# Preparation of a graph kernel: counts on two engines, source ranks in eight looped segments, target ranks only in a branch, an edge's words in one row

### What does this kernel compute?

```
h = relu(layernorm(x));  x += segment_sum((h @ W)[dst] * edge_weight[:, None], src) + b
h = relu(layernorm(x));  x += h + z_in[in_deg] + z_out[out_deg] + sigmoid(...) + sigmoid(...) \
                              + segment_sum(edge_attr_128 @ W_sum + b_sum, src)
h = relu(layernorm(x));  x += attention(h, src, dst, edge_weight)       # softmax over the edges of a target
h = relu(layernorm(x));  x += gru(segment_sum(h[src] + relvectors[edge_type_16], dst), h)
```

### Which lines change?

Counts of the source blocks: VectorE counts blocks 27 to 48 by comparison as before; ScalarE, for the 27 others, sums the signs of (edge of block − block number) over the columns, and VectorE takes half the differences. The source ranks are made by a hardware loop over eight segments of 98 columns, through a tile `pos_seg` that is copied from and to the rank tile in each. The target ranks leave VectorE's program; a branch of GpSimd, taken only where the targets aren't sorted, makes them (it isn't taken here). The four target arrays become one, `by_dst`, with four fp32 words per edge in a row, written from the tile `meta`; a window chunk is one gather, TensorE turns it straight from the gathered tile, and the casts on VectorE fall away. One-hot vectors are made for eight columns by one instruction, and all in-degree products precede the windows. The last partition's records are loaded with a shift, by two transfers a half turn in place of three. The first normalised pair moves from turn 12 to 16, the store of H0 from turn 40 to 43.

```diff
-    SEG = STEPS // 4
-    FIRST_PAIR = 12
-    STORE_TURN = 40
+    SEG = STEPS // 8
+    SEGS = STEPS // SEG
+    BY_ACT = 27
+    FIRST_PAIR = 16
+    STORE_TURN = 43
...
@@ sync
-                for n, name in (("src", "src"), ("dst", "dst"), ("wgt", "edge_weight"), ("typ", "edge_type_16")):
-                    sp.dma_start(by_dst[n][0:EDGES, :].rearrange("(a b) o -> a (b o)", a=32),
-                                 A[name].rearrange("(a b) -> a b", a=32)).then_inc(dst_copied, 16)
+                sp.wait_ge(meta_ready, META + 1)
+                for a, b in ((0, FULL), (FULL, EP - 1)):
+                    sp.dma_start(by_dst[a * STEPS:b * STEPS, :].rearrange("(p t) w -> p t w", t=STEPS),
+                                 meta[a:b, :, :]).then_inc(dst_copied, 16)
+                sp.dma_start(by_dst[(EP - 1) * STEPS:EDGES, :].rearrange("(p t) w -> p t w", p=1),
+                             meta[EP - 1:EP, 0:LAST_STEPS, :]).then_inc(dst_copied, 16)
...
                     if last:
-                        sp.dma_start(rec[EP - 1:EP, ks, 0:ED], rows[2][:, steps, :]).then_inc(rec_loaded[h], 16)
+                        shifted = bass.ds(turn * 2 * HALF + (h * HALF + SPARE), HALF)
+                        sp.dma_start(rec[FULL:EP, ks, 0:ED], rows[2][:, shifted, :]).then_inc(rec_loaded[h], 16)
@@ gpsimd
-                gp.wait_ge(ranked_steps, 2 * STEPS)
...
                 for ch in range(CHUNKS):
                     if ch >= 2:
-                        gp.wait_ge(win_cast, ch - 1)
-                    for n, name in enumerate(("src", "dst", "wgt", "typ")):
-                        w = windows[:, ch % 2, n, :]
-                        if name == "wgt":
-                            w = w.bitcast(F32)
-                        gp.indirect_dma_start(out=w, out_offset=None, in_=by_dst[name][0:EDGES + P, :],
-                                              in_offset=bass.IndirectOffsetOnAxis(ap=start_i["dst"][:, ch:ch + 1], axis=0)
-                                              ).then_inc(win_loaded[ch % 2], 16)
+                        gp.wait_ge(win_turned, ch - 1)
+                    gp.indirect_dma_start(out=windows[:, ch % 2, :, :].rearrange("p t w -> p (t w)"), out_offset=None,
+                                          in_=by_dst[0:EDGES + P, :],
+                                          in_offset=bass.IndirectOffsetOnAxis(ap=start_i["dst"][:, ch:ch + 1], axis=0)
+                                          ).then_inc(win_loaded[ch % 2], 16)
@@ scalar
+                def sign_sum(i, k, opening, g):
+                    if not opening or k >= 2:
+                        ac.wait_ge(act_counted, i - 1)
+                    nc.scalar.activation(junk[:, k % 2, :], hi[:], ACT.Sign, bias=edge[:, bass.ds(i + 1, 1)], scale=-1.0,
+                                         accum_out=signs[:, bass.ds(i + 1, 1)]).then_inc(act_counted, 1)
+
+                in_turns(ac, BY_ACT, 2, (0, sign_sum))
@@ tensor
+                    for h in range(2):
+                        pe.wait_ge(hot_ready, turn * 2 + h + 1)
+                        for k in range(8):
+                            nc.tensor.matmul(p_deg[:], oh_lo[:, h, k, :], oh_hi[:, h, k, :], start=opening and h == 0 and k == 0,
+                                             stop=True, skip_group_check=True).then_inc(hot_used, 1)
@@ vector
-                    in_turns(ve, BLOCKS, SB, (0, count_block))
+                    in_turns(ve, BLOCKS - low, SB, (0, count_block))
+                    ve.wait_ge(block_counted, before + BLOCKS - low)
+                    if side == "src":
+                        ve.wait_ge(act_counted, BY_ACT)
+                        d.link(nc.vector.tensor_tensor(cnt[:, 0:BY_ACT], signs[:, 1:BY_ACT + 1], signs[:, 0:BY_ACT], ALU.subtract))
+                        d.link(nc.vector.tensor_scalar(cnt[:, 0:BY_ACT], cnt[:, 0:BY_ACT], 0.5, None, ALU.mult))
...
-                    for seg in range(STEPS // SEG):
-                        cols = slice(seg * SEG, (seg + 1) * SEG)
-                        n = (nth * (STEPS // SEG) + seg) * BLOCKS
+                def place_segments():
+                    ve.nop().then_inc(placed, 1)
+                    with ve.Fori(0, SEGS) as seg:
+                        cols = bass.ds(seg * SEG, SEG)
+                        n = seg * BLOCKS
+                        nc.vector.tensor_copy(pos_seg[:], pos["src"][:, cols]).then_inc(seg_moved, 1)
...
-                            own_wait(ve, placed, i + n)
-                            nc.vector.copy_predicated(pos[side][:, cols], eq[:, k, :], cum_seg[:, k, :]).then_inc(placed, 1)
+                            if opening and k == 0:
+                                ve.wait_ge(seg_moved, seg * 2 + 1)
+                            own_wait(ve, placed, i + (n + 1))
+                            nc.vector.copy_predicated(pos_seg[:], eq[:, k, :], cum_seg[:, k, :]).then_inc(placed, 1)
...
+                        nc.vector.tensor_copy(pos["src"][:, cols], pos_seg[:]).then_inc(seg_moved, 1)
+                        own_wait(ve, seg_moved, seg * 2 + 2)
                         ve.nop().then_inc(ranked_steps, SEG)
...
+                        for out, field, w in ((oh_hi, hi_d, BLOCKS), (oh_lo, lo_d, P)):
+                            last = nc.vector.tensor_tensor(
+                                out[:, h, :, :], iota_b[:, 0:w].rearrange("p (a n) -> p a n", a=1).broadcast_to([EP, 8, w]),
+                                field[:, steps].rearrange("p (k b) -> p k b", b=1).broadcast_to([EP, 8, w]), ALU.is_equal)
```

More of the change, by code:

```diff
@@ L49 @@
 NW = D + ED + 1
+META = 4
+TYP_M, SRC_M, DST_M, WGT_M = range(META)
 DW = D + 16
@@ L198, in build @@
         src_records = dram("src_records", (EDGES + P + SPARE, REC))
-        by_dst = {n: dram(f"by_dst_{n}", (EDGES + P + SPARE, 1), F32 if n == "wgt" else I32)
-                  for n in ("src", "dst", "wgt", "typ")}
+        by_dst = dram("by_dst", (EDGES + P + SPARE, META))
         table_rows = {n: dram(f"table_{n}", (TABLE, 1), I32) for n in ("sb", "ss", "db")}
@@ L243, in prepare @@
     WIN_TURN, WIN_APART = 34, 2
-    STORE_TURN = 40
-    HOT_TURNS = STEPS // (8 * CHUNKS)
-    assert HOT_TURNS * 8 * CHUNKS == STEPS and WIN_TURN + (CHUNKS - 1) * WIN_APART < REC_TURNS
+    STORE_TURN = 43
+    HOT_TURNS = STEPS // 16
+    assert HOT_TURNS * 16 == STEPS and SEGS * SEG == STEPS and WIN_TURN + (CHUNKS - 1) * WIN_APART < REC_TURNS
     LOADS_SRC, LOADS_REST = 3 * 16, (3 * 3 + 2) * 16
@@ L257, in prepare @@
         hi_d = sb(ctx, "hi_d", [EP, STEPS], BF16)
-        lo_d = sb(ctx, "lo_d", [EP, STEPS])
+        lo_d = sb(ctx, "lo_d", [EP, STEPS], BF16)
         eq = sb(ctx, "eq", [EP, SB, SEG], U16)
@@ L262, in prepare @@
         cum = sb(ctx, "cum", [EP, STEPS])
+        pos_seg = sb(ctx, "pos_seg", [EP, SEG])
+        edge = sb(ctx, "edge", [P, BLOCKS])
+        signs = sb(ctx, "signs", [EP, BY_ACT + 1])
+        this_block, this_base = sb(ctx, "this_block", [EP, 1]), sb(ctx, "this_base", [EP, 1])
         ones_row = sb(ctx, "ones_row", [EP, SEG], BF16)
-        meta = sb(ctx, "meta", [EP, STEPS, 4])
+        meta = sb(ctx, "meta", [EP, STEPS, META])
         rec = sb(ctx, "rec", [EP, 2 * HALF, REC])
         pos_slot = sb(ctx, "pos_slot", [EP, 2 * HALF], I32)
-        word_slot = sb(ctx, "word_slot", [EP, 4, 4], I32)
+        word_slot = sb(ctx, "word_slot", [EP, 4, META])
         pos_one = sb(ctx, "pos_one", [EP, 4], I32)
         tail = sb(ctx, "tail", [P, REC])
-        tail_i = sb(ctx, "tail_i", [P, 2], I32)
+        tail_d = sb(ctx, "tail_d", [P, META])
         iota_i = sb(ctx, "iota_i", [P, P], I32)
@@ L280, in prepare @@
         first = sb(ctx, "first", [P, BLOCKS])
-        base = sb(ctx, "base", [EP, BLOCKS])
+        base = sb(ctx, "base", [EP, BLOCKS + 1])
         nt_i = sb(ctx, "nt_i", [P, BLOCKS], I32)
@@ L302, in prepare @@
         nmr = sb(ctx, "nmr", [P, BLOCKS])
-        oh_lo = sb(ctx, "oh_lo", [EP, 8, P], BF16)
-        oh_hi = sb(ctx, "oh_hi", [EP, 8, BLOCKS], BF16)
+        oh_lo = sb(ctx, "oh_lo", [EP, 2, 8, P], BF16)
+        oh_hi = sb(ctx, "oh_hi", [EP, 2, 8, BLOCKS], BF16)
         pair = sb(ctx, "pair", [EP - 1, 2], I32)
@@ L334, in prepare @@
         win_loaded = [sem(f"win_loaded{k}") for k in range(2)]
[L335 removed]
+        win_turned = sem("win_turned")
         win_out = sem("win_out")
@@ L342, in prepare @@
         spare_set, spare_placed = sem("spare_set"), sem("spare_placed")
+        hi_ready, act_counted, seg_moved = sem("hi_ready"), sem("act_counted"), sem("seg_moved")
+        dst_ranked = sem("dst_ranked")
         def load_grid(sp, t, ap, done):
@@ L366, in _ @@
                 rows = [attr[a * STEPS:b * STEPS, :].rearrange("(p t) d -> p t d", t=STEPS) for a, b in ((0, FULL), (FULL, EP - 1))]
-                rows.append(attr[(EP - 1) * STEPS:EDGES, :].rearrange("(p t) d -> p t d", p=1))
+                rows.append(attr[EDGES - (EP - FULL) * STEPS:EDGES, :].rearrange("(p t) d -> p t d", t=STEPS))
```

(157 more changed lines are left out.)

18 lines of the change are left out of this document (5 added, 13 removed).

### What does the profiler show before the change?

How to read it: one execution, slowest core, us unless ns; L and a number is a source line. 1 busy time by engine, 2 the same in 40 slices (tenths; PEclk the granted TensorE clock), 3 DMA queues, 4 the chain that set the end, 5 groups by cost and what they waited for, 6 DMA issues and landing times. The chain is left out here.

```text
span 5358.0 us, 106965 instructions
## 1 busy us (share of the span) xinstructions
PE 3563.8 (67%) x16542; PEld 2646.4 (49%) x16543; DVE 3934.9 (73%) x14051; ACT 1764.5 (33%) x6299; POOL 3684.0 (69%) x4313
## 2 busy tenths in 40 slices
PE   0000013535777777777789999999899687888887
PEld 0000001214555555545578888888799344445554
DVE  9949944757888887745588888888678666666665
ACT  0000000002333333233367777777666111111111
POOL 1777777775777777757666666666467777767774
PEclk9999999999999999978799999999999799988888
DMA  3333335534555555633233333333312343333332
GB/s 92 100 95 99 95 98 97 143 96 126 158 158 158 158 158 158 149 91 94 87 97 94 95 94 94 94 94 94 86 59 64 108 115 110 106 106 105 105 106 78
DMA packets 455299, 577.76 MB, mean 108 GB/s; under 512 B 82395, under 2 KB 357969, under 8 KB 455138
## 3 DMA queue, kind: packets, MB, share of 16 engines
q0 software_dynamic: 150496, 395.04, 25.7%
q1 hardware_dynamic: 304705, 181.71, 13.5%
HBM read 491.28 MB, written 86.76 MB: 108 GB/s over the span
## 5 line engine op out<-in xcount | busy, mean ns | idle before, releaser
L1333 POOL DMA_INDIRECT a_row<-h_rows,a_idx x832 | 787.0, 946 | 370.8 <-PE a_p_s L1459 191.0
L444 POOL DMA_INDIRECT src_records<-rec,pos_slot x784 | 791.5, 1010 | 356.8 <-issue 246.4
L1949 POOL DMA_INDIRECT r_row<-h_rows,r_idx x832 | 804.3, 967 | 316.7 <-issue 159.9
L826 POOL DMA_INDIRECT s_row<-h_rows,s_idx x832 | 793.8, 954 | 295.9 <-ACT s_idx L817 192.1
L838 PE MATMUL s_sums<-s_row,s_hotw 128*128 128x256 f32 x1664 | 582.9, 432 | 383.9 <-DMA s_row<-h_rows,s_idx 214.9
L1990 PE MATMUL r_p_s<-r_row,r_hot 128*128 128x272 f32 x1664 | 617.0, 485 | 226.8 <-DVE r_row L2124 207.9
L1436 PE MATMUL a_p_q<-nodes,a_hotT 128*128 x1664 | 570.0, 424 | 55.7 <-DVE a_score L1503 55.1
L1990 PEld LDWEIGHTS r_p_s<-r_row,r_hot 128*128 128x128 f32 x1664 | 344.8, 227 | 514.2 <-DVE r_row L2124 232.5
L864 DVE TENSOR_TENSOR nodes<-nodes,s_sums 128x385 f32 x832 | 461.9, 555 | 160.0 <-PE s_sums L839 136.7
L838 PEld LDWEIGHTS s_sums<-s_row,s_hotw 128*128 128x128 f32 x1664 | 251.4, 190 | 535.6 <-issue 377.7
L1459 PE MATMUL a_p_s<-a_row,a_masked 128*128 128x257 f32 x1664 | 497.0, 380 | 1.8 <-DVE sums L1540 1.1
(11 more groups left out here) (311 smaller groups left out, 8469.2 us busy)
## 6 DMA issues: line engine op xcount, KB each, us to landing
s_rec<-src_records SPq DMA_DIRECT2D x832, 66.0 KB, 1.9
rec<-in_edge_attr SPq DMA_DIRECT2D x98, 448.0 KB
s_row<-h_rows,s_idx POOLq DMA_INDIRECT x832
a_row<-h_rows,a_idx POOLq DMA_INDIRECT x832, 2.8
r_row<-h_rows,r_idx POOLq DMA_INDIRECT x832, 2.8
src_records<-rec,pos_slot POOLq DMA_INDIRECT x784
h_rows<-H SPq DMA_DIRECT2D x1, 6272.0 KB
x_rows<-nodes SPq DMA_DIRECT2D x49, 128.0 KB, 1.9
```

The lines of the kernel that those rows point to most:

```text
L444: gp.indirect_dma_start(out=src_records, out_offset=bass.IndirectOffsetOnAxis(ap=pos_slot[:, k:k + 1], axis=0), in_=rec[:, k, :], in_offse ...
L826: gp.indirect_dma_start(out=row[:, k, :], out_offset=None, in_=env["h0_rows"], in_offset=bass.IndirectOffsetOnAxis(ap=idx[:, k:k + 1], axis=0)
L1333: gp.indirect_dma_start(out=row[:, k, 0:D], out_offset=None, in_=env["h2_rows"], in_offset=bass.IndirectOffsetOnAxis(ap=idx[:, k:k + 1], a ...
L1949: gp.indirect_dma_start(out=row[:, k % R, 0:D], out_offset=None, in_=env["h3_rows"], in_offset=bass.IndirectOffsetOnAxis(ap=idx[:, k:k + 1 ...
```

### What were the times without the change?

| what | value |
|---|---|
| time, median of 3 runs | 5364.06 us (5362.07 to 5365.07) |
| profiled execution | 5359.77 us, span 5358.0 us |
| VectorE (DVE) busy | 3934.9 us, 73% |
| GpSimd (POOL) busy | 3684.0 us, 69% |
| TensorE (PE) busy | 3563.8 us, 67% |
| ScalarE (ACT) busy | 1764.5 us, 33% |

### Did it help?

The edit cost 1.8% of the run time.

The changed kernel takes 5458.7 us (median; 5453.8 to 5469.8) beside 5362.2 us before (5357.0 to 5365.1): 1.018 times the time before, 95% interval 1.017 to 1.019, slower by about 97 us.

What follows compares the result with a forecast made beforehand. GpSimd's scatter queue was taken to bound the preparation. Source counting 8, first ranking segment 24 and fewer window gathers 27 sum to 59 us won, giving 5305 us, range 5280 to 5335.

Steps and rivals of the forecast that it cites:

- The change acts in the preparation: Whole kernel: only the preparation gains, where GpSimd sets the end, by an earlier start or less queue work; 59 us.
- The earlier start: Preparation, ahead of GpSimd's first scatter at 112.0 us: source counting 8 us shorter, then ranking 24 us shorter.
- the counts: Start of preparation: 46.6 us on VectorE becomes 38 us on ScalarE, at 1.4 us per block; about 8 us won.
- the shorter first segment: Preparation, from the end of source counting to the first scatter: 98 columns instead of 196, 59 us becomes 35; 24 won.
- The window gathers: GpSimd's queue in the preparation: 28 become 7, each about 0.97 us plus 0.33 us of issue; 27 us won.
- only empty VectorE: Preparation: target ranks and grouped one-hot vectors just relieve VectorE, which is not the bound; no gain or loss counted.
- The rival that was named: Preparation: records, stores, denser VectorE work lengthen all 784 scatters, 1.34 to 1.45 us, eating the gain: 5391 us; slower has 0.04.

### Why was the prediction wrong?

**The main cause: VectorE's two largest loops were moved in its program.** The prediction forecast 5305 us and the kernel took 5458.7. The step that failed is that its sum has terms for the preparation alone ("The change acts in the preparation"): the stages behind it stand at nothing, and no reason is given. No line of them changes, but the attention and relation loops of VectorE came to stand where each turn has to fetch five instruction blocks anew, and these stages lost 72 and 75 us. With 40 idle instructions put ahead of them the changed kernel takes 5313.5 us instead of 5458.7; with 102 such instructions the kernel before takes 5493.5 instead of 5360.2, though nothing else of the change is in it. This is the whole sign of the result: without it the change is a gain of 0.9%, and 5313.5 us would have lain in the predicted range of 5280 to 5335, with misses that partly cancel, as told below.

**How it is seen.** The instruction queue carries 95 packets in 900 us of attention, where the kernel before has none. VectorE has idle time for which no semaphore is to blame ("issue") of up to 4.4 us at a time, once or a few times a turn. The others wait behind it: over ten turns of the relations GpSimd's waits for TensorE went from 68 to 117 us, and TensorE's for VectorE from 79 to 108. One turn of attention went from 44.3 us (1152.7 us for 832 tiles, 32 a turn) to 47.1.

**What decides whether a loop stalls.** Loops of 317 and of 275 instructions, counted in the built program (the places without its unconditional jumps), stalled at some places and ran free at others. Counted in blocks of 128 instructions, the bad places are those where a turn touches four blocks instead of three. That count foretold all three moves: 40 on, neither loop stalls; 96 on, attention alone (5396.1 us); the bad place rebuilt in the kernel before, both. It has one free value, the place where a block begins: 15 of the 128 possible ones give the right count for both loops in all the kernels measured. The traces don't show which blocks are kept or when one is dropped, so the rule beneath the count stays open. The Trainium skill, "Runtime: NRT & Kernel Launch", section "Instruction fetch mechanics", says that most engines hold 512 instructions and refill in blocks of 256, and that a taken branch to a block outside the two held forces a fetch before execution goes on. The fetches at each turn and the stalls of up to 4.7 us (in the kernel moved by 96) agree with its warning on branches; five packets of 8 KB a turn don't fit whole blocks of 256, and there the measurement decides. Nor do two blocks of 256 fit the moves: a loop of 317 would need a third at 60 neighbouring places out of 256, but it stalled in the changed kernel, ran free 40 further on and stalled again 96 further on.

**The earlier start came out, by luck.** The prediction split it into 8 us for the counts and 24 for the shorter first segment, 32 in all; the first scatter came at 77.8 us instead of 112.0, which is 34.2. But both terms were mis-sized, in opposite ways. The counts ended at 31.4 us instead of 52.7, which is 21 us: ScalarE made its 27 counts in 25 us, where 38 had been scaled from an activation of 256 elements. From there to the first scatter it took 46.4 us instead of 59.3, which is 13 and not 24: half the columns didn't make the ranking's instructions half as long, and a scan went from 618 to 420 ns only.

**The window gathers were right as a term.** 21 gathers fewer were to save 27 us of GpSimd's queue. Their busy time and issue together fell from 35.2 us (28 gathers) to 9.0 (7), which is 26.2.

**But the preparation won 42 us and not 59.** From the first scatter to the last only 7.8 us were won (1087.2 instead of 1095.0), where 27 were forecast. The step that failed here said that the grouped one-hot vectors "only empty VectorE". While VectorE made one-hots for eight columns by one instruction, scatters on GpSimd took 1.31 us instead of 0.97. With the 40 idle instructions' move in both kernels, leaving these instructions out took the time from 5313.5 to 5283.3 us. Over all 784 scatters the busy time went from 791.5 to 803.5 us only, since those beside the ranking became shorter at the same time: before, 1.04 us on average beside the ranks by source (112 to 300 us) and 1.06 beside those by target (435 to 655 us), which are gone; after, 0.98 (78 to 360 us). The one-hots of single columns had not lengthened a scatter; these are the 318 beside them (690 to 1145 us, before):

```profile
L444 POOL DMA_INDIRECT src_records<-rec,pos_slot x318 | 308.8, 971 | 113.1 <-issue 106.1 <-ACTq L512 6.9
```

From the first scatter on, GpSimd's idle time ahead of scatters, "issue" and waits for ScalarE together, grew by 5 us, from 260.9 to 265.6. Its longest wait comes in both kernels behind the store of the normalised rows: 9.8 us before, 12.2 after the change.

**How a one-hot holds a scatter up.** The timeline shows one scatter for each pair of grouped one-hots; this is one, with the larger one-hot that was running when it began, in the changed kernel with the 40 idle instructions:

```profile
524.84 1.22 DVE L775 TENSOR_TENSOR oh_lo<-iota_b,lo_d 128x1024 bf16<-128x1024 bf16 x1
```

```profile
525.59 1.31 POOL L453 DMA_INDIRECT src_records<-rec,pos_slot  x1 [0.31 <-issue]
```

The scatter ends 0.84 us behind the one-hot, and all 94 scatters that lie in the stretch from 515 to 670 us end 0.84 or 0.85 us behind theirs. The length of VectorE's instruction alone isn't the reason. In the changed kernel a scatter that began beside a comparison of two tiles ended 0.83 us behind it and took 2.26 us, while one within a reduction of similar length, with one tile as input, took 0.97:

```profile
491.91 2.73 DVE L691 TENSOR_TENSOR less<-iota,place_b 128x2401 uint16<-128x2401 f32 x1
...
497.37 2.66 DVE L693 TENSOR_REDUCE order_f<-less 128x49 f32<-128x2401 uint16 x1
```

```profile
493.21 2.26 POOL L453 DMA_INDIRECT src_records<-rec,pos_slot  x1 [0.30 <-issue]
...
498.48 0.97 POOL L453 DMA_INDIRECT src_records<-rec,pos_slot  x1 [0.30 <-issue]
```

The Trainium skill, "SBUF — State Buffer", section "SBUF: two separate sides", says that VectorE and GpSimd share one pair of ports, which an instruction holds exclusively and to its end; of VectorE's instructions, this concerns those in a two-port mode and, against a GpSimd instruction that reads SBUF, those with two inputs in SBUF. The trace agrees, by the ends above: the grouped one-hot compares two tiles, and the scatter reads its slots from a tile.

**The rival that was named had a part.** The prediction's way to the slower side, with 5391 us, was that denser VectorE work and other traffic make a scatter take 0.11 us longer throughout. One-hots did make scatters longer, but about 96 of 784, which is worth 30 us and not the whole gain.

### What carries over to other kernels?

Taking instructions out of an engine's program also moves every later loop of that engine; after such a change look at the instruction queue in steady loops first, and compare the times of the stages whose lines didn't change. If a loop of some hundred instructions fetches in each turn, put a few idle instructions ahead of it and measure: here 40 gave back 145 us, and 96 only 63, since they freed one loop of two. And an engine off the critical path is not free when its instructions lengthen those of the engine that is on it.

### What was not expected of the hardware?

- A loop of 275 instructions on VectorE can run without a single instruction fetch (before, and with the move by 40 or by 96) or with five packets of 8 KB a turn, by its place alone; the price was 75 to 79 us for 832 tiles, and 61 to 83 us for the loop of 317.
- A comparison of two 16-bit operands into 1024 elements a partition (1.21 us) and one into 392 (0.55 us), running without a break on VectorE, raised an indirect scatter of 128 rows on GpSimd from 0.97 to 1.31 us: it ended 0.84 us behind the comparison that was running when it began. Comparisons of one column, of a tile with one number a partition, did not lengthen it (0.97 us).
